# Second query tile first, halo keys in a later product, low weight parts last, and one contiguous tensor for the early loads

**Profiler page.** The page is one execution under the profiler, slowest core; times in us unless marked ns, Lnnn a source line. Parts: engine busy times, 40 slices in busy tenths (PEclk is TensorE's granted clock), DMA queues, the critical chain, the costliest instruction groups (busy, mean ns, idle before and its releaser), DMA issues.

```text
span 156.1 us, 3194 instructions; the slowest of 8 cores (154.9 to 156.1 us)
## 1 busy us (share of the span) xinstructions
PE 142.8 (91%) x1146; PEld 115.4 (74%) x1146; DVE 105.3 (67%) x335; ACT 88.9 (57%) x237; POOL 66.7 (43%) x75
## 2 busy tenths in 40 slices
PE   6997968988999999998999999799999999999960
PEld 5775857866787767875667779799988888887840
DVE  1777499896764896569889579628854313458593
ACT  3066466789990777866898362025775336454141
POOL 0355498824665654800173175400663031551151
PEclk9999999999999999999999999999999999999997
DMA  4899993000000000079981000240000000000033
GB/s 133 126 256 201 275 304 117 0 6 0 4 0 0 0 0 8 0 246 264 312 337 61 0 4 0 67 134 6 0 0 0 0 0 0 0 4 0 0 133 135
DMA packets 4895, 12.24 MB, mean 78 GB/s; under 512 B 1024, under 2 KB 2048, under 8 KB 4496
## 3 DMA queue, kind: packets, MB, share of 16 engines
q1 hardware_dynamic: 4736, 11.51, 25.8%
q0 software_dynamic: 144, 0.52, 1.2%
HBM read 10.99 MB, written 1.05 MB: 77 GB/s over the span
## 4 chain that ended last, share of the span: by engine, by line
PE 64%; DVE 8%; POOL 7%; DMA 6%; SPq 5%; ACT 4%; issue 3%; POOLq 1%; DVEq 0%; ACTq 0%
PE t_bank L608 10%; PE s_bank L584 9%; DMA w_raw<-w_q 6%; PE s_bank L445 5%; PE y_bank L483 5%; PE t_bank L584 5%; PE t_bank L454 4%; PE t_bank L458 3%; ACT probs L730 3%; PE y_bank L608 3%; PE y_bank L493 3%; PE y_bank L496 2%; PE t_bank L396 2%; PE s_bank L566 2%; PE t_bank L402 2%
## 5 line engine op out<-in xcount | busy, mean ns | idle before, releaser
L730 ACT ACTIVATE probs<-s_bank,neg_max 128x208 f32<-128x208 f32 x64 | 27.4, 440 | 13.9 <-DVE neg_max L1118 10.3
L1118 DVE CUSTOM_DVE_ANT_0 s_bank<-s_bank,mask_sb 128x208 f32<-128x208 f32 x64 | 22.0, 405 | 4.8 <-PE s_bank L445 4.8
L1007 POOL TENSOR_TENSOR wu_lo<-wu_raw,wu_hi 128x512 fp32r<-128x512 f32 x8 | 10.4, 1294 | 26.2 <-ACT wu_hi L681 17.2
L445 PE MATMUL s_bank<-kT,qT 32*64 32x208 f32 x256 | 12.3, 359 | 3.2 <-POOL qT L928 1.9
L730 ACT ACTIVATION_READ_ACCUMULATOR probs<-s_bank,neg_max 128x1 f32 x64 | 13.5, 211 | 0.0
L1320 DVE TENSOR_TENSOR h_sb<-g_sb,s_bank 128x512 f32<-128x512 f32 x8 | 5.4, 684 | 9.4 <-PE s_bank L601 9.4
L584 PE MATMUL s_bank<-x2T_hi,wd_hi 128*128 128x256 f32 (+1 forms) x36 | 11.7, 326 | 0.0
L584 PE MATMUL s_bank<-x2T_lo,wd_hi 128*128 128x256 f32 (+1 forms) x36 | 11.5, 319 | 0.0
L584 PE MATMUL s_bank<-x2T_hi,wd_lo 128*128 128x256 f32 (+1 forms) x36 | 11.5, 318 | 0.0
L445 PEld LDWEIGHTS s_bank<-kT,qT 32*64 32x64 f32 x256 | 4.9, 129 | 8.2 <-issue 2.9
L1109 DVE COPY pT_rest<-t_bank 80x512 f32<-80x512 f32 x16 | 10.7, 671 | 0.3 <-PE t_bank L458 0.3
(11 more groups left out here) (202 smaller groups left out, 403.4 us busy)
## 6 DMA issues: line engine op xcount, KB each, us to landing
wd_raw<-wd SPq DMA_DIRECT2D x1, 2304.0 KB, 11.6
wu_raw<-wu SPq DMA_DIRECT2D x1, 2304.0 KB, 18.2
w_raw<-w_q SPq DMA_DIRECT2D x4, 256.0 KB, 8.3
wo_raw_sb<-wo SPq DMA_DIRECT2D x1, 1024.0 KB, 11.4
x_all<-x_rows SPq DMA_DIRECT2D x3, 256.0 KB, 3.5
out_rows<-x_all SPq DMA_DIRECT2D x3, 256.0 KB, 2.1
cs_sb<-cs SPq DMA_DIRECT2D x2, 272.0 KB, 8.7
w_raw<-w_kv SPq DMA_DIRECT2D x2, 256.0 KB, 7.8
```

What stands on the lines that cost most here:

```text
L445: last = nc.tensor.matmul(s_bank[g][h * HALF:(h + 1) * HALF, 0:WINDOW], qT[head, r, group, at:at + HALF], kT[head, WINDOW_AT[b]:WINDOW_AT[ ...
L730: nc.scalar.activation(probs[:, c % 2, g, :], s_bank[g][:, 0:WINDOW], ACT.Exp, bias=neg_max[:, c % 2, g:g + 1], scale=-1.0, accum_out=row_ ...
L1007: nc.gpsimd.tensor_tensor(wu_lo[:, e % BUFS, :], wu_raw[:, e, :], wu_hi[:, e % BUFS, :].bitcast(F32), ALU.subtract).then_inc(wu_lo_ready, 1)
L1118: nc.vector.tensor_tensor_reduce(out=s_bank[g][:, 0:WINDOW], in0=s_bank[g][:, 0:WINDOW], in1=mask_sb[:, c // REP, :], scale=-SCALE, scalar ...
```

**Timings so far.**

| | before |
|---|---|
| time, median of 3 runs | 158.34 us (157.82 to 159.12) |
| profiled execution: its time / span of its slowest core | 157.88 us / 156.1 us |
| PE busy | 142.8 us (91%) |
| PEld busy | 115.4 us (74%) |
| DVE busy | 105.3 us (67%) |
| ACT busy | 88.9 us (57%) |
| POOL busy | 66.7 us (43%) |
| chain that ended last | PE 64%, DVE 8%, POOL 7%, DMA 6% (w_raw<-w_q), SPq 5% |

**Computes.**

```
x = x + layernorm(attention(layernorm(x)))
x = x + layernorm(moe(layernorm(x)))
attention: q = x Wq + bq (16 heads of 32), k, v = x Wkv + bkv (4 heads),
           rotary positions on q and k, causal softmax over a window of
           128 keys plus the first 16 (meta) keys, y Wo + bo
moe:       8 experts 512 -> 128 -> 512 with gelu, the top 2 weighted by
           the softmax of their logits, plus one shared expert
```

**Modification.** Attention takes tile 1 first, then 0, 2, 3 (`TILE_AT`). The first keys product covers the meta rows and tiles 0 and 1 (288 columns); the halo's keys (128 columns) are a product of their own in chunk 1, and are needed from chunk 4 on. In each projection the product with the low weight part comes last of the three, behind the one with the low part of x. The halo's rows are loaded, normalised and turned later, and the tile taken first is normalised on ScalarE, the next one on VectorE (they are `x_0` and `x_1` in the loads). `w_q2` and `w_q3` are loaded ahead of the second piece of the rotary table. On GpSimd the low part of `w_q3` is made behind the rotary step of queries 1, and that of `w_v` behind that of queries 2. All early loads come from one DRAM tensor in which each piece lies contiguous.

```diff
+TILE_AT = [1, 0, 2, 3]
...
-HALO, META_SET = 0, 2
-SET_OF = [1, 3, 4, 5]
+META_SET, HALO = 2, 3
+SET_OF = [0, 1, 4, 5]
 SETS = 6
-SHIFTED = [1, 3]
-
-K_COLS = [slice(0, 272), slice(272, 416), slice(416, WIDTH)]
-K_SETS = [META_SET, SET_OF[1], SET_OF[3]]
-GROUP_SETS = [SET_OF[1], SET_OF[3]]
+SHIFTED = [0, HALO]
+
+K_COLS = [slice(128, 416), slice(0, 128), slice(416, WIDTH)]
+K_SETS = [META_SET, HALO, SET_OF[3]]
+V_SETS = [HALO, SET_OF[3]]
+Q_SETS = [META_SET, SET_OF[3]]
...
+EARLY = [("x_0", (P, E)), ("ident", (P, P)), ("x_1", (P, E)), ("x_meta", (META, E)), ("w_k", (P, KC, P)), ("x_halo", (P, E)), ("w_q0", (P, KC, P)),
+         ("b_col", (P, 2, PARTS)), ("cs0_0", (P, 2, K_COLS[0].stop - K_COLS[0].start)), ("w_q1", (P, KC, P)), ("mask_0", (P, WINDOW)),
+         ("w_q2", (P, KC, P)), ("w_q3", (P, KC, P)), ("cs0_1", (P, 2, K_COLS[1].stop - K_COLS[1].start)), ("w_v", (P, KC, P)), ("x_23", (P, 2, E)),
+         ("mask_1", (P, TILES - 1, WINDOW)), ("cs1", (P, 2, GROUPS[1].stop - GROUPS[1].start)), ("wo", (P, REP, E)), ("gate", (P, KC, EXPERTS)),
+         ("lower", (P, EXPERTS, EXPERTS)), ("b_down", (BOT, UNITS))]
+EARLY_SHAPE = dict(EARLY)
...
+def piece_of(early, name):
+
+    at = 0
+    for n, shape in EARLY:
+        size = int(np.prod(shape))
+        if n == name:
+            break
+        at += size
+    flat = early[at:at + size].rearrange("(p n) -> p n", p=shape[0])
+    return flat if len(shape) == 2 else flat.rearrange("p (a b) -> p a b", a=shape[1])
...
-    uses = [(("xT", 0), "t0"), (("xT", 1), "t1"), (("xT", 2), "t2"), (("k", 0), "s0"), (("xT", 3), "s2"),
-            (("q_first", 0), "y"), (("q", 1), "t0")]
-    late = {0: [("k", 1), ("q", 2)],
-            1: [("q", 3)],
+    uses = [(("xT", 0), "t0"), (("xT", 1), "t1"), (("xT", 2), "t2"), (("k", 0), "s0"),
+            (("q_first", 0), "y"), (("q", 1), "t0"), (("xT", 3), "t1")]
+    late = {0: [("q", 2)],
+            1: [("k", 1), ("q", 3)],
...
-    i = 0
+    i = 1
...
-            sp.dma_start(x_all[:, 0, :], ins["x_rows"][0]).then_inc(ld_halo, 16)
-            sp.dma_start(x_all[:, 1, :], ins["x_rows"][1]).then_inc(ld_x0, 16)
-            sp.dma_start(ident[:, :], ins["ident"]).then_inc(ld_eye, 16)
-            sp.dma_start(x_meta[:, :], ins["x_meta"]).then_inc(ld_meta, 16)
-            sp.dma_start(w_raw[:, K_PART, :, :], ins["w_kv"][:, K_PART]).then_inc(ld_w[K_PART], 16)
-            sp.dma_start(x_all[:, 2, :], ins["x_rows"][2]).then_inc(ld_x1, 16)
-            sp.dma_start(b_col[:, :, :], ins["b_col"]).then_inc(ld_bcol, 16)
-            sp.dma_start(cs[0][:, :, K_COLS[0]], ins["cs0"][:, :, K_COLS[0]]).then_inc(ld_cs0[0], 16)
-            sp.dma_start(w_raw[:, Q_PART, :, :], ins["w_q"][:, 0]).then_inc(ld_w[Q_PART], 16)
-            sp.dma_start(w_raw[:, Q_PART + 1, :, :], ins["w_q"][:, 1]).then_inc(ld_w[Q_PART + 1], 16)
-            sp.dma_start(mask_sb[:, 0, :], ins["masks"][:, 0, :]).then_inc(ld_mask[0], 16)
-            sp.dma_start(cs[0][:, :, K_COLS[1]], ins["cs0"][:, :, K_COLS[1]]).then_inc(ld_cs0[1], 16)
-            sp.dma_start(w_raw[:, Q_PART + 2, :, :], ins["w_q"][:, 2]).then_inc(ld_w[Q_PART + 2], 16)
-            sp.dma_start(w_raw[:, Q_PART + 3, :, :], ins["w_q"][:, 3]).then_inc(ld_w[Q_PART + 3], 16)
-            sp.dma_start(w_raw[:, V_PART, :, :], ins["w_kv"][:, V_PART]).then_inc(ld_w[V_PART], 16)
-            sp.dma_start(x_all[:, 3:5, :], ins["x_rows"][3:5].rearrange("t p e -> p t e")).then_inc(ld_xb, 16)
-            sp.dma_start(mask_sb[:, 1:TILES, :], ins["masks"][:, 1:TILES, :]).then_inc(ld_mask[1], 16)
-            sp.dma_start(cs[1][:, :, :], ins["cs1"]).then_inc(ld_cs1, 16)
-            sp.dma_start(wo_raw[:, :, :], ins["wo"]).then_inc(ld_wo, 16)
+            def load(piece, tile, landed):
+                sp.dma_start(tile, piece_of(ins["early"], piece)).then_inc(landed, 16)
+
+            load("x_0", x_all[:, 1, :], ld_x0)
+            load("ident", ident[:, :], ld_eye)
+            load("x_1", x_all[:, 2, :], ld_x1)
+            load("x_meta", x_meta[:, :], ld_meta)
+            load("w_k", w_raw[:, K_PART, :, :], ld_w[K_PART])
+            load("x_halo", x_all[:, 0, :], ld_halo)
+            load("w_q0", w_raw[:, Q_PART, :, :], ld_w[Q_PART])
+            load("b_col", b_col[:, :, :], ld_bcol)
+            load("cs0_0", cs[0][:, :, K_COLS[0]], ld_cs0[0])
+            load("w_q1", w_raw[:, Q_PART + 1, :, :], ld_w[Q_PART + 1])
+            load("mask_0", mask_sb[:, 0, :], ld_mask[0])
+            load("w_q2", w_raw[:, Q_PART + 2, :, :], ld_w[Q_PART + 2])
+            load("w_q3", w_raw[:, Q_PART + 3, :, :], ld_w[Q_PART + 3])
+            load("cs0_1", cs[0][:, :, K_COLS[1]], ld_cs0[1])
+            load("w_v", w_raw[:, V_PART, :, :], ld_w[V_PART])
+            load("x_23", x_all[:, 3:5, :], ld_xb)
+            load("mask_1", mask_sb[:, 1:TILES, :], ld_mask[1])
+            load("cs1", cs[1][:, :, :], ld_cs1)
+            load("wo", wo_raw[:, :, :], ld_wo)
             sp.dma_start(b_out[:, :], ins["L0_attn_bo"].partition_broadcast(P)).then_inc(ld_bo, 16)
-            sp.dma_start(gate_raw[:, :, :], ins["gate"]).then_inc(ld_gate, 16)
-            sp.dma_start(lower[:, :, :], ins["lower"]).then_inc(ld_small, 16)
-            sp.dma_start(b_down[:, :], ins["b_down"]).then_inc(ld_small, 16)
+            load("gate", gate_raw[:, :, :], ld_gate)
+            load("lower", lower[:, :, :], ld_small)
+            load("b_down", b_down[:, :], ld_small)
...
+                wait_emptied(pe, ("xT", newest))
+                for c in range(KC):
+                    nc.tensor.matmul(bank[:, 0:n], w_hi[:, m, c, :], xT_lo[:, c, cols], start=False, stop=False)
                 pe.wait_ge(w_lo_ready[m], 1)
                 for c in range(KC):
-                    nc.tensor.matmul(bank[:, 0:n], w_lo[:, m, c, :], xT_hi[:, c, cols], start=False, stop=False)
-                wait_emptied(pe, ("xT", newest))
-                for c in range(KC):
-                    last = nc.tensor.matmul(bank[:, 0:n], w_hi[:, m, c, :], xT_lo[:, c, cols], start=False, stop=(c == KC - 1))
+                    last = nc.tensor.matmul(bank[:, 0:n], w_lo[:, m, c, :], xT_hi[:, c, cols], start=False, stop=(c == KC - 1))
                 last.then_inc(t_full, 1)
...
-                if c == 0:
-                    pe.wait_ge(q_first, 1)
-                    wait_emptied(pe, ("xT", 3))
-                elif group or r:
+                if group or r:
...
-                    b = 2 * t + h
+                    b = 2 * TILE_AT[t] + h
...
             keys(0)
-            x_transposes(3)
             queries(0)
             queries(1)
+            x_transposes(HALO)
...
+                if c == 1:
                     keys(1)
                 if c < 2:
                     queries(c + 2)
...
-            normalise_in(1)
+            normalise_in(0)
             xT_high(0)
             w_high(K_PART)
             xT_high(1)
             xT_high(META_SET)
-            normalise_in(3)
             w_high(Q_PART)
-            xT_high(3)
             w_high(Q_PART + 1)
             w_high(Q_PART + 2)
-            w_high(Q_PART + 3)
+            normalise_in(HALO)
             act.wait_ge(ld_bcol, 16)
             empty_queries(1)
-            w_high(V_PART)
+            xT_high(HALO)
+            w_high(Q_PART + 3)
...
+                if c == 0:
+                    w_high(V_PART)
...
             w_low(K_PART)
-            rsqrt_in(3)
             w_low(Q_PART)
+            rsqrt_in(HALO)
             w_low(Q_PART + 1)
             w_low(Q_PART + 2)
-            w_low(Q_PART + 3)
             rope_queries(1)
 
             for c in SLOTS:
                 if c == 0:
-                    w_low(V_PART)
+                    w_low(Q_PART + 3)
                 if c in (1, 2):
                     rope_queries(c + 1)
+                if c == 1:
+                    w_low(V_PART)
...
-                at = (0, P)[t]
-                cols = slice(Q_GROUPS[0].start + at, (Q_GROUPS[0].start + P, Q_GROUPS[0].stop)[t])
+                at = (P, 0)[t]
+                cols = slice(Q_GROUPS[0].start + at, (Q_GROUPS[0].stop, Q_GROUPS[0].start + P)[t])
...
-            normalise_in(0)
-            shift_in_of(1)
+            shift_in_of(0)
             variance_in(META_SET)
+            normalise_in(1)
             normalise_in(META_SET)
             xT_low(0)
-            variance_in(3)
             xT_low(1)
-            shift_in_of(3)
             xT_low(META_SET)
+            variance_in(HALO)
             rope_in_bank(("k", 0), K_PART, kT[:, K_COLS[0]], K_COLS[0], k_roped[0])
-            xT_low(3)
+            shift_in_of(HALO)
             rope_first_queries(0)
...
-                    rope_in_bank(("k", 1), K_PART, kT[:, K_COLS[1]], K_COLS[1], k_roped[1])
+                    xT_low(HALO)
+                if c == 2:
                     rope_first_queries(1)
-                if c in (1, 2):
-                    variance_in(c + 3)
+                    variance_in(4)
```

(44 more changed lines are left out.)

**After the run.** Change in run time: +1.1%.

The changed kernel took 160.30 us as the median of 10 runs, the kernel before 158.91 us as the median of 10: a ratio of 1.0109 (95% interval 1.0080 to 1.0137), so it is slower by 1.1%. The profiled execution took 159.67 us, and the span of its slowest core is 157.9 us, 1.8 us longer than before. The arithmetic is the same, and so is the busy time of VectorE.

A forecast was written before the change was run, and what follows sets the result against it. Up to about 27 us the third query weight's load and GpSimd behind it were taken to bind. Gains of 1.29 and 0.65 us made 1.9 us, less 0.6 us lost on VectorE left 1.3 us: 157.0 us, range 155.3 to 158.7 us.

The forecast's parts named there:

- The load of the third query weight binds, and GpSimd's low part behind it: Up to about 27 us: moving the low part gains 1.29 us, loading the weight ahead of rotary table an estimated 0.65 us.
- The first keys come some 0.5 us later, ahead of the load that binds: At the start: the tile taken first gets the 0.81 us ScalarE normalisation, perhaps delaying first keys 0.5 us, off the binding path.
- 0.6 us is lost since VectorE has 2.76 us of slack and gets 0.68 us more: VectorE, 18 to 37 us: the halo's low part enters its idle time, too little slack, so 0.6 us of gain is lost.
- What is won before 37 us reaches the end, since TensorE is busy from there on: From 37 us on TensorE is busy without a gap, so time won earlier carries through to the end.
- The way to end slower that was named: VectorE limits chunks 1 and 2; with the 0.5 us late start costs 1.5 us, 159.8 us; over 1% slower: chance 0.09.

**Why the prediction was wrong.**

The forecast was 157.0 us, faster; measured were 160.3 us and 1.1% slower. The main cause: VectorE's variances of the third and fourth tiles of rows stand one attention chunk later in its list, in chunks 2 and 3 instead of 1 and 2. There they hold up the maxima of chunk 4 (of its scores, which ScalarE's exponentials wait for), TensorE pauses for 2.14 us ahead of its turn of the fourth tile, and on six of eight cores its clock falls to half behind that. With the variances put back and all else as changed the kernel took 157.27 us, 1.0% faster than before; with only the variances moved, the kernel before became 1.6% slower. The move costs 3.0 us (160.30 against 157.27 us): 1.4 us of it is the clock (with the pause filled by repeated transposes the changed kernel took 158.94 us), and the other 1.6 us the lateness itself.

The same sum can be read core by core, in one profiled execution of each kernel (us, the range over the eight cores). The second rows are the second piece of rows that VectorE takes up, which the first keys product waits for; the turn is that of the fourth tile on TensorE, behind the pause.

| kernel | VectorE begins on the second rows | from there to the start of the turn | from there to the end of the core's span |
|---|---|---|---|
| before | 4.4 to 5.2 | 31.3 to 31.8 | 119.2 to 119.4 |
| changed | 5.3 to 6.7 | 30.8 to 31.0 | 119.1 and 119.2 on the two cores that kept the clock, 120.4 to 120.9 on the six that did not |
| changed, variances put back | 5.4 to 7.3 | 29.2 to 29.3 | 119.1 to 119.7 |
| changed, pause filled | 5.7 to 7.5 | 30.7 to 30.8 | 119.0 to 119.3 |
| before, contiguous loads alone | 4.3 to 6.5 | 31.0 | 119.0 to 119.3 |

The moved variances make the middle stretch 1.5 us longer on every core, and the lower clock makes the last one 1.2 to 1.8 us longer, on the cores that fell alone.

- "The load of the third query weight binds, and GpSimd's low part behind it": right for the kernel before, and the wait of 1.46 us for GpSimd's rotary step is gone. The forecast was 1.9 us earlier for chunk 1; on the slowest cores it is 3.67 us. The load was mis-sized: 0.65 us was counted, for the order alone, but the weight is split at 13.7 to 14.9 us on the eight cores, and was at 15.1 to 17.7 us before; the contiguous pieces, put alone into the kernel before, raised the mean rate of the cores from 209 to 312 GB/s from 13 to 18 us. But not all of the 3.67 us was won. A keys product of some 1.4 us stood between the scores of chunks 0 and 1 before (18.66 to 20.07 us), and now one stands behind those of chunk 1 (21.66 to 23.19 us): the scores of chunk 2 follow them by 5.6 us on every core, where it was 3.5 us, and are only 1.60 us earlier.
- "The first keys come some 0.5 us later, ahead of the load that binds": this was counted as nothing, and that does not hold. On the slowest cores the first keys product starts 1.1 us later (11.73 against 10.63 us), and in the changed kernel the start binds: the distance from the second rows to the turn is the same on all cores within 0.3 us, so a core that gets these rows later ends later by as much. They now go out third, behind the identity (at 1.65 us, before at 1.19 us).
- "0.6 us is lost since VectorE has 2.76 us of slack and gets 0.68 us more": this is the step that failed. It weighed VectorE's work over 19 us, and the total is indeed nearly unchanged. But slack is only of use where it lies. In the changed kernel VectorE still waits 1.20 us and 1.00 us for ScalarE's query rows ahead of its swaps in chunks 1 and 2, while from there to the maxima of chunk 4 it is full: the variances take 1.09 us each with their small steps, and the move takes one of them out of the wait of 1.00 us and puts one into chunk 3, where it also brings a wait of 0.44 us for its inverse root. The diff shows the move, and the sum left it out.
- "What is won before 37 us reaches the end, since TensorE is busy from there on": this held, with the opposite sign. From the turn to the end it is 119.0 to 119.7 us on every core that kept its clock, in each of the kernels above; on the slowest cores 1.93 us late at 43 us became 1.8 us of span.
- The way to end slower that was named, VectorE as the limit, to 159.8 us, had the right engine, but put it down to the halo's keys and the second half of the first queries in chunks 1 and 2. With both left where the change put them and the variances put back, the kernel is faster, so they did not make it slower than before; they do stand in the stretch from chunk 1 to chunk 2 that became 2.1 us longer. The fall of the clock was in no step.

What remains of the change is a gain of 1.3 us between the medians (157.27 against 158.58 us), 1.6 us by the ratio. That this is the 1.3 us that was forecast for all of it is luck: more was won at chunk 1 than was counted, and more was lost behind it and at the start. The contiguous loads alone gave 0.8 us in the old order. The rest of the change (the order of the tiles, GpSimd's list and the low weight parts at the end of each projection) shortens the stretch from the second rows to the turn from 31.0 to 29.2 us, but most of that goes with the later start of these rows, 6.6 us in the mean of the cores against 5.1 us. How the 1.8 us divides between the three was not measured.

**What to carry to other kernels.**

When a diff reorders an engine's list, write down for every chunk what that engine does between two results that others wait for, before and after; a total over many chunks hides a piece that moves from a chunk with waits into one without. A pause of TensorE can cost more than its length, since the clock may fall behind it, so the price of a late result is the pause and the slower stretch after it (here 1.6 and 1.4 us). When a load that binds is made faster, ask what binds next: here it was the rows at the very start, which the change had put one place back in the queue. And when a change of several parts is slower, undo the cheapest part first: here one of them cost 3.0 us and hid a gain of 1.3 us.

**What the runs showed of the hardware that was not expected.**

- A recorded wait of 2.14 us between two bursts of transposes was enough for six of eight cores to show half the clock (0.50 or 0.56 in 38 to 40 us); two cores with a wait of 2.15 us kept 1.00. With the variances moved in the kernel before, again six of eight fell behind such a wait. In both, a core that fell took 120.4 to 120.9 us from there to its end, and one that did not 119.1 or 119.2 us. In the kernel before, with 0.61 us, no core fell there. Sixteen further transposes in the pause, whose results nobody needed, kept the clock on all eight and were worth 1.4 us.
- Loads of the same bytes in the same order went from 267 to 290 GB/s from 8 to 13 us and from 209 to 312 GB/s from 13 to 18 us (means of the eight cores) when each piece was made contiguous in DRAM, and issuing the first mask from between 0.83 and 2.27 us to between 0.43 and 0.91 us. The second piece of rows did not gain from it: VectorE began on it at 4.4 to 5.2 us on the eight cores of the kernel before, at 4.3 to 6.5 us with the contiguous loads alone, and at 5.3 to 6.7 us in the changed kernel. So a higher rate of all did not mean that this early piece came earlier. In the changed kernel it goes out one place later; why the cores differ was not tried.
